# Cross-attention block: the split of the row maxima moves from VectorE to GpSimd

**Profile.** The page is one execution under the profiler, slowest core; times in us unless marked ns, Lnnn a source line. Parts: engine busy times, 40 slices in busy tenths (PEclk is TensorE's granted clock), DMA queues, the critical chain, the costliest instruction groups (busy, mean ns, idle before and its releaser), DMA issues.

```text
span 320.1 us, 5574 instructions
## 1 busy us (share of the span) xinstructions
PE 274.5 (86%) x2073; PEld 196.7 (61%) x2073; DVE 217.0 (68%) x431; ACT 188.8 (59%) x351; POOL 87.2 (27%) x85
## 2 busy tenths in 40 slices
PE   1966875999797997998997979998999999789895
PEld 1751343576345684865775758664966786568884
DVE  5767874464867959876469678867478665364944
ACT  1643652655947587777454786966365787335722
POOL 2302000410301166670001487420030246053100
PEclk9995659695979999999999999999999999999999
DMA  5533244821153001114203011121030000000000
GB/s 172 167 122 64 82 136 137 244 70 61 61 156 127 6 28 62 64 59 131 68 33 100 15 54 59 52 82 44 34 133 0 2 0 2 2 1 0 2 33 33
DMA packets 23358, 21.60 MB, mean 67 GB/s; under 512 B 4516, under 2 KB 20468, under 8 KB 23332
## 3 DMA queue, kind: packets, MB, share of 16 engines
q1 hardware_dynamic: 20544, 17.06, 17.3%
q10 hardware_dynamic: 2788, 4.20, 3.9%
HBM read 10.50 MB, written 1.05 MB: 36 GB/s over the span
## 4 chain that ended last, share of the span: by engine, by line
PE 43%; DVE 18%; ACT 16%; SPq 11%; issue 5%; POOL 3%; ACTq 2%; DMA 1%; DVEq 0%
PE post_ps L532 7%; PE om L604 6%; PE pre_ps L519 6%; DVE neg_max L1365 5%; PE s L577 4%; SPq L447 4%; PE post_ps L536 4%; SPq L436 4%; PE s L594 4%; ACT probs L1033 4%; ACT q_stack L1024 2%; PE s L532 2%; DVE ft L1448 1%; PE post_ps L873 1%; POOL y_l L1754 1%
## 5 line engine op out<-in xcount | busy, mean ns | idle before, releaser
L1365 DVE TENSOR_REDUCE neg_max<-s 128x1 f32<-128x512 f32 x128 | 83.3, 683 | 16.1 <-PE s L577 15.3
L1033 ACT ACTIVATE probs<-s 128x512 f32<-128x512 f32 x128 | 75.6, 599 | 28.7 <-PE s L594 28.0
L577 PE MATMUL s<-k_stack,q_stack 97*128 97x512 bf16 x128 | 51.6, 431 | 12.0 <-DVE neg_max L1365 6.3
L594 PE MATMUL s<-q_stack,k_stack 109*128 109x256 bf16 x256 | 52.7, 291 | 6.2 <-ACT probs L1033 5.0
L594 PEld LDWEIGHTS s<-q_stack,k_stack 109*128 109x128 bf16 x256 | 21.5, 104 | 22.3 <-ACT probs L1033 7.5
L577 PEld LDWEIGHTS s<-k_stack,q_stack 97*128 97x128 bf16 x128 | 12.7, 102 | 36.5 <-DVE neg_max L1365 20.2
L604 PE MATMUL om<-probs,vals 128*17 128x256 f32 x512 | 34.9, 393 | 0.0
L1695 POOL TENSOR_TENSOR ln<-ln,minus_half 128x2 f32<-128x2 f32 x8 | 5.6, 702 | 66.2 <-DVE ln L1313 66.0
L604 PEld LDWEIGHTS om<-probs,vals 128*17 128x17 f32 x512 | 12.1, 98 | 13.9 <-issue 7.9
L1391 DVE TENSOR_TENSOR y_l<-post_ps,y_h 128x512 fp32r<-128x512 f32 x12 | 8.3, 690 | 16.9 <-ACT y_h L1047 16.9
L1024 ACT ACTIVATE q_stack<-om 13x1024 bf16<-13x1024 bf16 x16 | 16.3, 1016 | 5.1 <-PE om L584 4.7
(11 more groups left out here) (329 smaller groups left out, 705.1 us busy)
## 6 DMA issues: line engine op xcount, KB each, us to landing
k_stack<-kp SPq DMA_DIRECT2D x96, 64.0 KB
q_stack<-qp SPq DMA_DIRECT2D x90, 32.0 KB
cx<-in_ctx_dram SPq DMA_DIRECT2D x4, 512.0 KB, 4.5
pcx<-in_ctx_dram ACTq DMA_DIRECT2D x3, 512.0 KB, 3.7
xz<-in_x_dram SPq DMA_DIRECT2D x5, 256.0 KB, 2.9
raw_late<-in_L_xattn_fc_w_dram SPq DMA_DIRECT2D x1, 1024.0 KB, 5.1
raw_late<-in_L_xattn_proj_w_dram SPq DMA_DIRECT2D x1, 1024.0 KB, 9.6
h<-in_x_dram ACTq DMA_DIRECT2D x3, 256.0 KB, 2.7
```

Of the source, the lines that this page charges most:

```text
L577: pe.matmul(s1[:, s % 2, :], q_stack[0:ROW_MAX, hd, chunk(t)], k_stack[0:ROW_MAX, hd, :], start=True, stop=True).then_inc(s1_full, 1)
L594: mm = pe.matmul(s2[:, s % 2, i * LQ:(i + 1) * LQ], k_stack[:, hd, chunk(k)], q_stack[:, hd, :], start=True, stop=True)
L1033: act.activation(probs[:, g % 2, s // 2, k:k + 2, :], s2[:, s % 2, :].rearrange("p (k n) -> p k n", k=2), ACT.Exp).then_inc(s2_free, 1)
L1365: dve.tensor_reduce(neg_max[:, g % 2, s % 2, s // 2:s // 2 + 1], s1[:, s % 2, :], AX.X, ALU.max, negate=True).then_inc(s1_free, 1)
```

**Starting point.**

- median time: 321.09 us
- the profiled execution's own time: 322.16 us
- its span: 320.1 us
- TensorE busy: 274.5 us (86%)
- VectorE busy: 217.0 us (68%)
- ScalarE busy: 188.8 us (59%)
- GpSimd busy: 87.2 us (27%)
- TensorE's share of the chain that ended last: 43%
- VectorE's share of it: 18%
- ScalarE's share of it: 16%
- GpSimd's share of it: 3%
- the four operations of a split on VectorE, medians: 177, 168, 181, 178 ns
- one split from 146.90 us to its end on VectorE: 0.81 us
- VectorE's idle time ended by ScalarE's y_h: 16.9 us
- VectorE's idle time ended by TensorE's scores: 15.3 us

**Reference program.**

```python
# layer 0 (D = 256, H = 16, HD = 16, INNER = 1024)
x = layer_norm(hidden, ln1_w, ln1_b)
q = heads(x @ q_w + q_b); k = heads(ctx @ k_w + k_b); v = heads(ctx @ v_w + v_b)
scores = einsum('bhqd,bhkd->bhqk', q, k) / sqrt(HD)
scores = where(mask, scores, finfo.min)
attn = softmax(scores, axis=-1)
out = merge(einsum('bhqk,bhkd->bhqd', attn, v)) @ cproj_w + cproj_b
hidden = out + hidden
y = gelu(layer_norm(hidden, ln2_w, ln2_b) @ fc_w + fc_b) @ proj_w + proj_b
x = hidden + y
# layer 1 (256 wide, one head)
probs = softmax((x @ w_q.T) @ (ctx @ w_k.T).T / sqrt(256))
x = x + alpha * ((probs @ (ctx @ w_v.T)) @ w_o.T)
```

**Modification.** The function `split_max` with its four operations and its waits is taken out of VectorE's program and put word for word into GpSimd's. GpSimd calls it at the same slots, at the head of the slot; in the prologue it calls it behind its last key part, with a wait for VectorE's fills of `max_cols`.

```diff
@@ VectorE
-            def split_max(b, g):
-                step = 3 * (NG * b + g)
-                part = [max_cols[:, :, ROW_MAX + i:ROWS:3] for i in range(3)]
-                neg = neg_max[:, g % 2, :, :]
-                dve.wait_ge(s1_free, NS * b + SLOTS * (g + 1))
-                await_(dve, rows_ps, NG * b + g)
-                dve.tensor_copy(part[0], neg).then_inc(max_step, 1)
-                dve.wait_ge(max_step, step + 1)
-                dve.tensor_tensor(max_rest[:], neg, part[0], ALU.subtract).then_inc(max_step, 1)
-                dve.wait_ge(max_step, step + 2)
-                dve.tensor_copy(part[1], max_rest[:]).then_inc(max_step, 1)
-                dve.wait_ge(max_step, step + 3)
-                dve.tensor_tensor(part[2], max_rest[:], part[1], ALU.subtract).then_inc(max_split, 1)
...
@@ prologue
-                split_max(0, 0)
@@ attend
-                    if s == SPLIT_AT:
-                        split_max(nb, ng)
@@ GpSimd
+            def split_max(b, g):
+                step = 3 * (NG * b + g)
+                part = [max_cols[:, :, ROW_MAX + i:ROWS:3] for i in range(3)]
+                neg = neg_max[:, g % 2, :, :]
+                pool.wait_ge(s1_free, NS * b + SLOTS * (g + 1))
+                await_(pool, rows_ps, NG * b + g)
+                pool.tensor_copy(part[0], neg).then_inc(max_step, 1)
+                pool.wait_ge(max_step, step + 1)
+                pool.tensor_tensor(max_rest[:], neg, part[0], ALU.subtract).then_inc(max_step, 1)
+                pool.wait_ge(max_step, step + 2)
+                pool.tensor_copy(part[1], max_rest[:]).then_inc(max_step, 1)
+                pool.wait_ge(max_step, step + 3)
+                pool.tensor_tensor(part[2], max_rest[:], part[1], ALU.subtract).then_inc(max_split, 1)
+
+            def attend(b, g, s):
+                nb, ng = ahead(b, g)
+                if s == SPLIT_AT and nb < B:
+                    split_max(nb, ng)
@@ prologue
+                pool.wait_ge(dve_const, 2)
+                split_max(0, 0)
+                for s in range(START):
+                    attend(0, 0, s)
@@ iteration
-                for at in range(START, START + NS):
+                for at, ab, g, s, attends in slots(b, last):
+                    if attends:
+                        attend(ab, g, s)
```

**Effect.** The edit cost 1.5% of the run time.

The kernel after the change takes 324.88 us (median of 4 runs, 323.07 to 327.37); the kernel before takes 320.84 us over 4 runs, the three of the table and one that was made beside them. It is 1.0146, with a 95% interval of 1.0091 to 1.0201: slower by 1.5%. The profiled execution took 324.18 us, with a span of 322.4 us against 320.1.

The account below looks back on a forecast made before the run. The prediction took TensorE to bound the kernel, with short waits on VectorE. Some 3 us for slower splits and 0.5 us for the bias addition, less 1.5 us credit, gave +2 us on 321.1: 323 us, range 318.5 to 330.

Parts of the forecast that it names:

- Where TensorE waits: TensorE's transposes behind the split: it waited for the split 9 times, 5.7 us in all; the other seven splits have slack.
- The price of a small operation on GpSimd: The split's four operations on GpSimd: 0.22 us each, 1.1 to 1.2 us a split against 0.81; some 3 us on nine.
- The 702 ns of the small power operation: Rival for GpSimd's split: at that cost per operation a split takes 2.9 us, kernel past 335 us; one chance in ten.
- Collisions: GpSimd still in its bias addition when the last maximum ends: split delayed up to 0.5 us, three times; 0.5 us counted.
- VectorE's freed time: Some 0.8 us off VectorE 16 times; 1.5 us credited, where work that others wait for follows a split.

**Why the prediction was right in its direction and short in its size.**

The prediction was 323 us, from 321.09, and the measured time is 324.88; the forecast loss was 2 us, and the measured one 4.0 us by medians. Slower by over 1% had a chance of 0.42 in it, and within 1% one of 0.43.

**Main cause.** The split of the maxima stands between the last maximum of a group and TensorE's transpose, and at nine of sixteen groups TensorE is idle for it. GpSimd takes longer over that piece, by 0.28 us where nothing is in its way and by 0.67 to 1.20 us at four places where something is. In the steady stretch of the kernel, from the last maximum of the second batch's second group to the last transpose (163.29 us before), there are six such waits. They added 3.06 us, and the stretch grew by 3.05 us. With GpSimd splitting only groups 0 and 3 of each batch, where TensorE mostly waits, the kernel took 324.52 us, a ratio of 1.0129; with GpSimd splitting only the other half, 320.41 us, a ratio of 1.0003.

**Where TensorE waits: right.** I had taken nine splits as those that count, from TensorE's nine waits for the split in the trace before. Nine it was after, too, and its idle time for them went from 5.7 to 10.7 us.

**The price of a small operation on GpSimd: right, a little high for a split.** I had no row of that form and estimated 0.22 us for each of the four from two larger ones, and 1.1 to 1.2 us with the gaps and the handover. Measured were medians of 204 to 215 ns, 1.05 us for the four and 1.16 to 1.18 us from maximum to transpose. I set that against VectorE's 0.81 us, which is without a handover, and so forecast 0.3 to 0.4 us more a split; from maximum to transpose VectorE takes 0.90 us, and the difference is 0.28, or 2.5 us for nine splits where I had put 3. The 702 ns of the small power operation, which I had named as a danger, is not the price of every small operation. The Trainium skill, "GPSIMD Engine Reference", section "3. Performance versus the Vector engine", has GpSimd at 1.96 times VectorE's time for a two-input addition of 2,048 columns. With 8 columns the trace shows 205 against 168 ns, 1.22 times: the ratio for large tiles doesn't carry over to small ones.

**Collisions: mis-sized, the first failed term.** I counted 0.5 us in all for GpSimd being busy with its bias addition when the maximum is ready, and thought of nothing else. Over the usual 0.28 us the four disturbed places added 2.3 us. The trace has three things. The bias addition is in the way twice and not three times, as I had it (the third one, at 266.38 us, comes behind the last split); from the last maximum to the first copy it takes 0.49 us there in place of 0.06. VectorE's `fx`, an operation of the gelu with both operands in SBUF, then meets the split's first copy there, 0.67 us in place of 0.20. And two more first copies stand beside a VectorE operation with two operands in SBUF, 1.13 and 0.60 us in place of 0.20. Two of the meetings are in the steady middle batches, where 0.79 and 0.77 us were added in place of 0.28. When VectorE was made to wait for the split's end, all first copies took 0.19 to 0.20 us, the steady stretch 165.25 us in place of 166.34, and the kernel 321.18 us, a ratio of 1.0031 in place of 1.0146. What I overlooked is that the move itself made these meetings: on VectorE the split and the next operation stand in one queue, on two engines they start together.

The Trainium skill, "SBUF — State Buffer", section "Who interferes with whom", has the rule: "A DVE instruction with two SBUF inputs contends with a GpSimd instruction that reads SBUF", and the one that comes second then waits, while a `tensor_reduce` on this chip never contends. The trace agrees: the 8-column copy lasted until the 1,024-column operation of VectorE was over (85.94 and 85.87 us), and beside VectorE's 0.69 us row maximum of a score tile of the second attention (`stat`, in the timeline after, 147.65 to 148.34 us) GpSimd's operations took their usual 0.21 us; beside an operation like `fx` but with one operand in PSUM (`wa_l`, 30.80 to 31.48 us) the first copy took its usual 0.20. By that rule the first copy would last as long as what is left of `fx`, some 0.5 to 0.6 us, at three places, and 1.1 us at the one with 1,024 columns. The rows have 0.60 to 0.67 and 1.13 us.

**VectorE's freed time: wrong, the second failed term.** I credited 1.5 us for some 0.8 us taken off VectorE at each split. In the steady stretch the loss is the whole of the added waits, 3.05 of 3.06 us, so the credit there is nothing. VectorE was 10.3 us less busy over the kernel, and waited 6.5 us longer for TensorE's scores (21.8 in place of 15.3 us). What follows a split on VectorE was not what others waited for, or was held up by the collision. Only behind the stretched copy at 84.75 us was part given back: 1.20 us was added, and the next last maximum came 0.60 us later (11.93 in place of 11.33 us after it), since VectorE had done its work on the weights beside the split, and not behind it.

The sum as the traces have it: 3.05 us in the steady stretch and 0.60 us ahead of it, some 3.7 us, against the forecast 3.5 less 1.5. Both failed terms made the forecast too low, and the price of a split, put a little too high, hid some 0.5 us of it. The measured 1.46% of 320.84 us is 4.7 us, with an interval of 2.9 to 6.5.

What stays open is the size of what the collisions cost in the whole kernel. With VectorE held, the whole kernel is 3.7 us faster than the changed one, and the traces show only 1.4 us of it behind the first 85 us. Among executions with a mean granted clock of 0.951 or 0.952 the spans are 317.7 us before, 321.3 after the change and 319.4 with VectorE held, so 3.6 us for the change, as the traces' sum has it, and 1.9 us for the hold; but only one execution of the changed kernel had that clock. The profiled execution with VectorE held came to the beginning of the steady stretch after 93.65 us, against 96.68, at a granted clock of 0.94 between 54 and 85 us where the changed kernel's had 0.78; the 12 executions with VectorE held had mean clocks of 0.946 to 0.956, the 4 of the changed kernel 0.936 to 0.952, and the 29 of the kernel before 0.936 to 0.957. Whether the hold brings that clock or the executions had it by chance, these runs don't tell. Nor do they show a kernel with the split on GpSimd that is faster than the one before. The run with VectorE held and the bias addition moved behind the split took 321.58 us (ratio 1.0040, 1.0012 to 1.0068). Where TensorE waited in the steady stretch, it was 1.16 to 1.17 us from maximum to transpose, but the bias addition met `fx` one operation later, and `fx` took 1.77 in place of 0.69 us.

**What to carry to other kernels.**

A piece of work that somebody waits for is priced by the time from its input to its consumer, not by how busy its engine is: 10 us off an engine that is 68% busy brought nothing that the steady stretch shows, and 0.28 to 1.20 us more in seven waits cost over 1%. Before a small operation goes to GpSimd, look in the timeline at what VectorE will do at that moment once it is free, and whether that has two operands in SBUF; a copy of 8 columns can then take as long as that operation. Where only some of the moved pieces are waited for, move the others: eight of the sixteen splits went to GpSimd at no measurable cost (ratio 1.0003), though with no gain either.

**What the runs showed of the hardware.**

The first 97 us differ between the profiled executions by more than the change costs. Up to the last maximum of the second batch's second group, the profiled executions took 97.11 us before, 96.68 us after the change, and 92.58 us in the run with groups 1 and 2 on GpSimd. The windows of 54 to 85 us of those three, in that order (stretch, length, busy time of PE, PEld, DVE, ACT and POOL, then the granted clock, DMA share and GB/s):

```profile
54.00:85.00 31.00, 27.65 (x178) 17.79 (x178) 16.55 (x30) 20.35 (x36) 7.63 (x7) 0.78 0.40 121
```

```profile
54.00:85.00 31.00, 28.24 (x180) 17.00 (x180) 16.70 (x26) 21.19 (x39) 9.51 (x16) 0.78 0.41 129
```

```profile
54.00:85.00 31.00, 25.13 (x186) 15.67 (x186) 18.96 (x35) 23.25 (x41) 8.49 (x11) 0.94 0.42 132
```

The granted clock is 0.78 in the first two and 0.94 in the third, and TensorE did more matmuls in less busy time there (186 in 25.13 us against 178 in 27.65). In the eight microseconds from 46 us TensorE was busy for 6.70, 6.50 and 6.18 us, and in those from 70 us the clock was 0.61, 0.56 and 1.00, so the traces don't say what decides it. From 97 to 260 us the granted clock is 1.00 in all of them, which is why the steady stretch could be compared to some hundredths of a microsecond. The 29 executions of the kernel before that were made beside the experiments took 317.59 to 322.40 us, with mean granted clocks from 0.956 at the fast end to 0.936 at the slow end.
